# A state-space stage's weights loaded and prepared one stage earlier, between the last two products of a spiking stage

## The chip, the cores and the metric

One core of one Trainium2 chip. The metric is the device time of one execution in microseconds; the kernel before took 2295.32 us (median of three runs, 2286.49 to 2296.2). Engines: TensorE (PE), VectorE (DVE), ScalarE (ACT), GpSimd (POOL) and SyncE (SP), whose queue issues the DMAs here.

## The reference, cut to what matters

The reference runs eight sub-layers on x of shape (2, 1024, 128), each as x + f(layernorm(x)). Stages 1 to 3 are these:

```python
x = x + _L0_ffn_ref(_layernorm(x, axis=-1), L0_ffn_W_fc, L0_ffn_W_proj)          # stage 1
x = x + _L0_attn_b_ref(_layernorm(x, axis=-1), ...)                               # stage 2
x = x + _L0_ffn_ref(_layernorm(x, axis=-1), L0_ffn_W_fc, L0_ffn_W_proj)          # stage 3

# spiking feed-forward
h = jnp.square(jax.nn.relu(jnp.einsum('bsd,fd->bsf', x, W_fc)))
y = jnp.einsum('bsf,df->bsd', h, W_proj)
# five steps of mem = 0.9 mem + y - reset; the mean number of spikes is returned

# state-space stage
xn = resid * jax.lax.rsqrt(jnp.mean(resid * resid, -1, keepdims=True) + EPS) * norm_w
skip = jnp.einsum('bld,ed->ble', xn, skip_w)
x = jnp.einsum('bld,ed->ble', xn, in_w)
x = jax.nn.silu(conv_b + sum((xp[:, k:k + L, :] * conv_w[:, k] for k in range(K))))
delta = jax.nn.softplus(jnp.einsum('ble,re->blr', x, wd1) @ wd2.T + wd2_b)
Bt, Ct = einsum(x, wb), einsum(x, wc);  A = -jnp.exp(A_log)
# scan over time, then (y + x * W_D) * silu(skip), times out_w, plus resid
```

## The kernel before, in words

All eight stages run on one core, in order. X, the residual stream, stays in SBUF as 16 tiles of 128 tokens (2 batches of 1024). Each engine has one instruction stream, written by hand, which takes the stages in order; a stage has a function for each engine (`s1_pe`, `s1_act`, `s1_dve`, ...), and semaphores tie them. `x_done` counts finished pieces of X: 12 when stage 1 is done. An engine never goes past a wait, so what stands behind a wait in its stream waits too.

A stage begins with a layer norm (`ln_dve`, `ln_pool`, `ln_pe`, `ln_act`). VectorE takes the statistics of the 16 tiles (L148, L152), GpSimd makes rstd (L179, L180; for stage 2 a second one, L186 to L189), VectorE normalizes (L157, and L166 in stage 2), TensorE transposes four tiles at a time (L198), and ScalarE and VectorE split the result into a high and a low part, XH and XL, so that three matmuls (`mm3`, L46 to L48) give an fp32 product.

Stage 1, the spiking feed-forward, goes over four chunks of 512 tokens. For each chunk `s1_pe` makes four up-projections (mm3 into banks 2 and 3), ScalarE takes relu, VectorE squares (L894), and `down` (L853, 16 matmuls in the program, 32 in the trace, where each of these fp32 matmuls shows twice) makes the down-projection into bank 4 or 5, one chunk behind: down(k, 2) follows the up-projections of chunk 3, and down(k, 3) closes the stage. VectorE turns the product into a count of spikes with five compare instructions, which write a result that the next one reads (`spikes`, L878 to L881), and adds it to X (L885). Its last two counts, spikes(2) and spikes(3), follow each other. Banks 0 and 1 belong to the layer norm, and 6 and 7 are not used in stage 1.

Stage 2 prepares its weights before its layer norm. SyncE waits for `x_done` 12 (L1197) and issues fifteen loads (L1200 to L1215), all counted by `s2_w`. TensorE waits for all fifteen, transposes in_w, skip_w, wd1, wd2, A_log, out_w, wb and wc (15 transposes, L1281 to L1291, banks 2 to 4). ScalarE copies the results to SBUF (L1393 to L1402, one of them Exp for A; `s2_wc` counts 8). VectorE waits for all eight and takes the low parts of in_w and skip_w (L1500, L1501). Only then does each engine's stream come to the layer norm. GpSimd's `s2_consts` makes `spread` in stage 1 after its rstd (L1228, L1230), waits for `x_done` 12 and makes `gather` and some zeros (L1235 to L1241), waits for `s2_wc` 8 for one more memset (L1243), and goes to the layer norm. After the norm come the input projections (IN_SEQ), the convolution (L1511, L1513), the step sizes and 64 scans (L1560).

SBUF is shared by all stages through arenas: `tf(...)` cuts buffers from AF in order, `tr(...)` from AR, and every stage starts at 0. Stage 1 uses the first 7680 words of AF and the first 1024 of AR (fcT, the up-projection weights).

Of the kernel before, what the change touches and what calls it, by code (L numbers as in the profile page):

```python
# [14 lines left out]
P = 128  # L15
# [39 lines left out]
def build(nc, a, out, upto=8):  # L55

    ctx = ExitStack()
    with ctx:
# [762 lines left out]
        def s1_load(q, s):  # L821
            q.wait_ge(x_done, X_AFTER[s])
            q.dma_start(wfc_raw, a["L0_ffn_W_fc"].rearrange("(c p) d -> p c d", p=P)).then_inc(s1_w, 16)
            q.dma_start(wpj_raw, a["L0_ffn_W_proj"]).then_inc(s1_w, 16)

        def s1_pe(pe, s):
            k = s // 2
            pe.wait_ge(s1_w, 32 * (k + 1))
            for c in range(FF):
                pe.transpose(bank(2)[:, P * c:P * c + P], wfc_raw[:, c, :], ident[:, :])  # L830
            for c in range(FF):
                ins = pe.transpose(bank(3)[:, P * c:P * c + P], wpj_raw[:, P * c:P * c + P], ident[:, :])
            ins.then_inc(s1_wT, 1)
            ln_pe(pe, s)
            pe.wait_ge(s1_flo, k + 1)
            for i in range(4):
                pe.wait_ge(ln_lo, 4 * s + i + 1)
                for c in range(FF):
                    n = 16 * k + 4 * i + c
                    wait(pe, s1_h, n - 1)  # L840
                    mm3(pe, bank(2 + n % 2), (fcT[0][:, P * c:P * c + P], fcT[1][:, P * c:P * c + P]),
                        xt(512 * i, 512)).then_inc(s1_z, 1)
                if i:
                    down(pe, k, i - 1)
            down(pe, k, 3)
# [11 lines left out]
        def s1_act(act, link, s):  # L857
# [5 lines left out]
            for n in range(16 * k, 16 * k + 16):  # L863
                act.wait_ge(s1_z, n + 1)
                wait(act, s1_h, n - 1)
                act.activation(ffr[:, n % 2, :], bank(2 + n % 2), ACT.Relu).then_inc(s1_r, 1)

        def s1_dve(dve, link, s):
# [19 lines left out]
            for i in range(4):  # L888
# [7 lines left out]
                if i:  # L896
                    spikes(i - 1)
            spikes(3)
# [209 lines left out]
        tf, tr = carver(AF, AF_WORDS), carver(AR, AR_USED)  # L1108
        sw_raw = tf(EC, D)
# [17 lines left out]
        xp_a = tf(EC, L + 8)  # L1127
        dl = [tf(EC, L), tf(EC, L)]
        bbs = [tf(L), tf(L)]
        ccs = [tf(L), tf(L)]  # L1130
# [65 lines left out]
        def s2_load(q, s):  # L1196
            q.wait_ge(x_done, X_AFTER[s])  # L1197
# [17 lines left out]
            q.dma_start(gain[:, 2:3], a["L1_attn_a_beta"].rearrange("a b (p c) -> p (a b c)", c=1)).then_inc(s2_w, 16)  # L1215
            for b in range(B):
# [61 lines left out]
        def s2_pe(pe, s):  # L1278
            pe.wait_ge(s2_w, 16 * (N2W + 1))
            for c in range(EC):  # L1280
                pe.transpose(bank(2)[:, P * c:P * c + P], iw_raw[:, c, :], ident[:, :])  # L1281
                pe.transpose(bank(2)[:, 256 + P * c:256 + P * c + P], sw_raw[:, c, :], ident[:, :])
            for c in range(EC):
                pe.transpose(bank(3)[:, DT * c:DT * c + DT], wd1_raw[0:DT, P * c:P * c + P], ident[0:DT, 0:DT])
                pe.transpose(bank(3)[0:DT, P + P * c:2 * P + P * c], wd2_raw[:, c, :], ident[:, :])
            pe.transpose(bank(3)[:, 384:384 + EC * NG], al_raw[0:EC * NG, :], ident[0:EC * NG, 0:EC * NG])
            for c in range(EC):
                pe.transpose(bank(4)[:, P * c:P * c + P], ow_raw[:, P * c:P * c + P], ident[:, :])
                pe.transpose(bank(4)[:, 256 + NS * c:256 + NS * c + NS], wb_raw[0:NS, P * c:P * c + P],
                             ident[0:NS, 0:NS])  # L1290
                ins = pe.transpose(bank(4)[:, 320 + NS * c:320 + NS * c + NS], wc_raw[0:NS, P * c:P * c + P],  # L1291
                                   ident[0:NS, 0:NS])
            ins.then_inc(s2_wT, 1)
            ln_pe(pe, s)
# [95 lines left out]

        def s2_act(act, link, s):
            act.wait_ge(s2_wT, 1)
            act.activation(inT[0], bank(2)[:, 0:256], ACT.Copy).then_inc(s2_wc, 1)  # L1393
            act.activation(skT[0], bank(2)[:, 256:512], ACT.Copy).then_inc(s2_wc, 1)
            act.activation(wcat[:, :, 0:DT], bank(3)[:, 0:P].rearrange("p (c r) -> p c r", c=EC),
                           ACT.Copy).then_inc(s2_wc, 1)
            act.activation(wd2T[0:DT], bank(3)[0:DT, P:P + E2], ACT.Copy).then_inc(s2_wc, 1)
            link(act.activation(negA, bank(3)[:, 384:384 + EC * NG], ACT.Exp))
            act.activation(negA, negA, ACT.Copy, scale=-1.0).then_inc(s2_wc, 1)
            act.activation(owT, bank(4)[:, 0:256].rearrange("p (c d) -> p c d", c=EC), ACT.Copy).then_inc(s2_wc, 1)  # L1400
            for lo, o in ((DT, 256), (DT + NS, 320)):
                act.activation(wcat[:, :, lo:lo + NS], bank(4)[:, o:o + EC * NS].rearrange("p (c n) -> p c n", c=EC),  # L1402
                               ACT.Copy).then_inc(s2_wc, 1)
# [93 lines left out]

        def s2_dve(dve, link, s):
            dve.wait_ge(s2_wc, 8)
            dve.tensor_tensor(inT[1], bank(2)[:, 0:256], f32(inT[0]), ALU.subtract).then_inc(s2_wl, 1)  # L1500
            dve.tensor_tensor(skT[1], bank(2)[:, 256:512], f32(skT[0]), ALU.subtract).then_inc(s2_wl, 1)  # L1501
# [756 lines left out]
```

## Time and profile before

| | |
|---|---|
| median of three runs | 2295.32 us (2286.49, 2295.32, 2296.2) |
| the profiled execution | 2285.96 us, of which the span of the trace is 2284.2 us |
| TensorE busy | 1869.8 us (82%) |
| VectorE busy | 1675.7 us (73%) |
| ScalarE busy | 1107.3 us (48%) |
| GpSimd busy | 1022.5 us (45%) |
| mean granted TensorE clock | 0.919 of full speed |

Times in the trace are microseconds from the span's start. A row of the chain gives start, duration and what it was ("SPq" is the SyncE queue issuing, "DMA" a transfer from issue to landing, "issue" time without a named wait). A row of the timeline gives start, duration, engine, line, operation, output <- input, count, and in brackets how long the engine had been idle and what ended that. Durations of one instruction can overlap the next one's, since they are pipelined.

### The profile page before, as it was taken

How to read it: one execution, taken by the hardware profiler on the slowest of the kernel's cores; microseconds unless marked ns; L12 is line 12 of the kernel's file. 1: busy time of each engine (PE TensorE's matmuls, PEld its weight loads, DVE VectorE, ACT ScalarE, POOL GpSimd, SP SyncE). 2: the span in 40 equal slices, each digit the busy share in tenths (PEclk: the TensorE clock that was granted, in tenths of full speed). 3: DMA queues.
4: the chain of work that ended last, by engine and by line, in shares of the span. 5: the costliest groups of instructions: out<-in, count | busy, mean ns of one | idle time of the engine just before them, and what ended most of it. 6: DMA issues, size and time to landing. Idle time of an engine off the chain costs nothing.

```text
span 2284.2 us, 32109 instructions
## 1 busy us (share of the span) xinstructions
PE 1869.8 (82%) x12288; PEld 1210.5 (53%) x12288; DVE 1675.7 (73%) x2158; ACT 1107.3 (48%) x1830; POOL 1022.5 (45%) x382
## 2 busy tenths in 40 slices
PE   7988999854888885559999977788878777499998
PEld 5444444343444444447777754455555455377776
DVE  4655556255899985547777689999999999467666
ACT  2344445421634322115555566666676766355554
POOL 3476767411277750110000048788888999300000
PEclk8898999876999997669999999899999999699999
DMA  2112111000200000011010000000000000100000
GB/s 70 29 38 48 29 29 29 1 10 11 37 0 0 1 1 10 5 47 42 15 37 19 1 1 1 1 1 1 2 1 2 1 2 1 42 28 28 14 1 19
DMA packets 34014, 37.53 MB, mean 16 GB/s; under 512 B 5763, under 2 KB 21382, under 8 KB 33862
## 3 DMA queue, kind: packets, MB, share of 16 engines
q1 hardware_dynamic: 33334, 34.43, 6.0%
q8 instruction: 98, 1.61, 0.3%
q10 hardware_dynamic: 528, 1.05, 0.2%
q14 instruction: 54, 0.44, 0.1%
HBM read 19.48 MB, written 1.05 MB: 9 GB/s over the span
## 4 chain that ended last, share of the span: by engine, by line
PE 40%; issue 19%; DVE 19%; POOL 14%; ACT 4%; DMA 2%; SPq 1%; POOLq 0%; DVEq 0%; ACTq 0%; PEldq 0%
PE ps L46 9%; PE ps L47 8%; PE ps L48 7%; DVE negm L2122 7%; POOL AF L685 6%; POOL hc L1274 3%; POOL AF L1274 3%; PE ps L489 2%; PE ps L473 2%; PE ps L514 1%; DVE AF L2129 1%; PE ps L853 1%; POOL AR_plain L1982 1%; DVE AR L1063 1%; DVE AR L1057 1%
## 5 line engine op out<-in xcount | busy, mean ns | idle before, releaser
L1083 DVE TENSOR_TENSOR AF<-ps,AF 128x512 f32<-128x512 f32 x256 | 176.9, 691 | 182.8 <-ACT AF L1037 181.9
L2122 DVE TENSOR_REDUCE negm<-ps 128x64 bf16<-128x1024 f32 x256 | 302.4, 1220 | 11.3 <-PE ps L1999 11.2
L685 POOL TENSOR_TENSOR AF<-AF 128x2048 f32<-128x2048 f32 (+3 forms) x73 | 234.2, 3209 | 153.8 <-ACT AF L625 147.8
L46 PE MATMUL ps<-XH,AR 128*128 128x512 f32 x616 | 257.1, 417 | 35.1 <-DVE AF L894 18.1
L1037 ACT ACTIVATE AF<-ps 128x512 f32<-128x512 f32 x256 | 152.9, 597 | 260.6 <-PE ps L48 258.6
L1982 POOL TENSOR_TENSOR AR_plain<-AF 128x2048 f32<-128x2048 f32 x64 | 261.8, 4092 | 38.2 <-ACT AF L2076 37.4
L2096 ACT ACTIVATE AF<-ps 128x1024 f32<-128x1024 f32 x192 | 196.5, 1023 | 146.6 <-PE ps L2008 144.8
L47 PE MATMUL ps<-XL,AR 128*128 128x512 f32 x616 | 248.0, 403 | 0.0
L48 PE MATMUL ps<-XH,AR 128*128 128x512 f32 x616 | 247.3, 402 | 0.0
L2008 PE MATMUL ps<-negm,ident_bf 128*128 128x512 bf16 x512 | 161.0, 397 | 96.3 <-DVE negm L2122 96.1
L625 ACT ACTIVATE AF<-ps 128x512 f32<-128x512 f32 (+1 forms) x304 | 155.6, 576 | 146.0 <-PE ps L476 82.8
L2129 DVE TENSOR_REDUCE AF<-AF 128x128 f32<-128x2048 f32 x96 | 219.1, 2283 | 0.5 <-ACT AF L2096 0.5
L1063 DVE TENSOR_TENSOR AR<-AF,AR 128x512 fp32r<-128x512 f32 x256 | 174.5, 682 | 0.8 <-ACT AR L1049 0.7
L46 PEld LDWEIGHTS ps<-XH,AR 128*128 128x128 f32 x616 | 119.7, 194 | 76.4 <-DVE AF L894 22.0
L1049 ACT ACTIVATE AR<-AF 128x512 fp32r<-128x512 f32 x256 | 159.8, 624 | 0.4 <-DVE AF L1083 0.2
L1999 PE MATMUL ps<-AF_rounded,AR 128*128 128x256 f32 x704 | 149.9, 337 | 0.8 <-ACT AF L2096 0.8
L1560 DVE TENSOR_TENSOR_SCAN AF<-ps,AF 128x1024 f32<-128x1024 f32 x64 | 146.6, 2291 | 2.2
L1486 ACT ACTIVATE ps<-ps,AF 128x1024 f32<-128x1024 f32 x64 | 69.6, 1088 | 148.4 <-PE ps L1342 148.4
L1982 POOL TENSOR_TENSOR hc<-AF 128x2048 f32<-128x2048 f32 x32 | 131.0, 4093 | 12.7 <-ACT AF L2076 12.1
L755 DVE TENSOR_REDUCE AF<-ps 128x1 f32<-128x384 f32 (+3 forms) x176 | 103.5, 637 | 43.8 <-PE ps L517 43.4
L48 PEld LDWEIGHTS ps<-XH,AR 128*128 128x128 f32 x616 | 120.0, 195 | 27.4
L47 PEld LDWEIGHTS ps<-XL,AR 128*128 128x128 f32 x616 | 120.2, 195 | 23.5
(309 smaller groups left out, 3948.2 us busy)
## 6 DMA issues: line engine op xcount, KB each, us to landing
AR<-AR SPq DMA_DIRECT2D x96, 128.0 KB, 2.4
AF<-in_L_ffn_Wg_dram SPq DMA_DIRECT2D x19, 256.0 KB, 2.7
AF<-in_L_ffn_Wu_dram SPq DMA_DIRECT2D x19, 256.0 KB, 3.0
AF<-in_L_ffn_Wd_dram SPq DMA_DIRECT2D x19, 256.0 KB, 3.8
AF<-AF SPq DMA_DIRECT2D x16, 64.0 KB, 2.4
AF<-AR_plain SPq DMA_DIRECT2D x16, 64.0 KB, 2.4
out_dram<-X SPq DMA_DIRECT2D x1, 1024.0 KB, 5.1
AF<-in_L_attn_a_Wq_dram SPq DMA_DIRECT2D x1, 512.0 KB, 4.0
```

Source lines behind the costliest of these rows:

```text
L46: pe.matmul(out, ah, bh, start=start, stop=False)
L47: pe.matmul(out, ah, bl, start=False, stop=False)
L48: return pe.matmul(out, al, bh, start=False, stop=stop)
L685: pool.tensor_tensor(zacc[u % 2][:, :, c0:512], zacc[u % 2][:, :, c0:512], pt[t % 4][:, :, 0:w], ALU.add).then_inc(s0_zp, 1)
L1049: act.activation(mhh[:, m % 3, :], mh[:, m % 3, :], ACT.Copy).then_inc(m_hh, 1)
L1063: dve.tensor_tensor(mhl[:, m % 3, :], mh[:, m % 3, :], f32(mhh[:, m % 3, :]), ALU.subtract).then_inc(m_hl, 1)
L1083: dve.tensor_tensor(mh[:, m % 3, :], bank(2 + m % 2), msg[:, m % 3, :], ALU.mult).then_inc(m_h, 1)
L1982: pool.tensor_tensor(p6[m % 3].rearrange("p (j q i) -> p j q i", j=HJ, i=2), e6[m % 4].rearrange("p (j q i) -> p j q i", j=HJ, i=2), w6i[: ...
L2008: ins = pe.matmul(bank(2 * (j % 3) + h).rearrange("p (j q i) -> p j q i", j=4, i=2), ident_bf[:, :], negm6[:, j % 4, :].unsqueeze(1).unsqu ...
L2096: act.activation(o[:, :, q0:q0 + 2 * SUB], bank(2 * (j % 3), 2).rearrange("p (j c) -> p j c", j=HJ), ACT.Exp).then_inc(s6_e, 1)
L2122: dve.tensor_reduce(negm6[:, j % 4, :], bank(2 * (j % 3), 2).rearrange("p (j q i) -> p q j i", j=HJ, i=2), mybir.AxisListType.XY, ALU.max, ...
L2129: dve.tensor_reduce(z6[:, m % 2, :], e6[m % 4].rearrange("p (j q i) -> p q j i", j=HJ, i=2), mybir.AxisListType.XY, ALU.add).then_inc(s6_z ...
```

## The change

The fifteen loads move into a function `s2_load_weights`, which SyncE calls in stage 1 right behind that stage's own two loads. The transposes move into `s2_weights_pe`, which TensorE runs between down(k, 2) and down(k, 3) of stage 1, into banks 6, 7 and 0. The copies move into `s2_weights_act`, behind ScalarE's sixteenth relu of stage 1. The two splits move into `s2_weights_dve`, between spikes(2) and spikes(3). Stage 3, the second spiking stage, calls none of them. Four large buffers of stage 2 (xp_a, dl, bbs, ccs) are cut from AF first, so that the weights lie behind all that stage 1 uses. TensorE waits for `s2_wc` 8 before stage 2's layer norm writes bank 0. The number and shape of the instructions stay the same.

```diff
@@ s1_load
             q.dma_start(wpj_raw, a["L0_ffn_W_proj"]).then_inc(s1_w, 16)
+            if s == 1:
+                s2_load_weights(q)
@@ s1_pe
                 if i:
                     down(pe, k, i - 1)
+            if s == 1:
+                s2_weights_pe(pe)
             down(pe, k, 3)
@@ s1_act
                 act.activation(ffr[:, n % 2, :], bank(2 + n % 2), ACT.Relu).then_inc(s1_r, 1)
+            if s == 1:
+                s2_weights_act(act, link)
@@ s1_dve
                 if i:
                     spikes(i - 1)
+            if s == 1:
+                s2_weights_dve(dve)
             spikes(3)
@@ buffers of stage 2
         tf, tr = carver(AF, AF_WORDS), carver(AR, AR_USED)
+        xp_a = tf(EC, L + 8)
+        dl = [tf(EC, L), tf(EC, L)]
+        bbs = [tf(L), tf(L)]
+        ccs = [tf(L), tf(L)]
         sw_raw = tf(EC, D)
...
         gather = tf(4, 32)
-        xp_a = tf(EC, L + 8)
-        dl = [tf(EC, L), tf(EC, L)]
-        bbs = [tf(L), tf(L)]
-        ccs = [tf(L), tf(L)]
@@ s2_load
-        def s2_load(q, s):
-            q.wait_ge(x_done, X_AFTER[s])
+        def s2_load_weights(q):
...
             q.dma_start(gain[:, 2:3], a["L1_attn_a_beta"].rearrange("a b (p c) -> p (a b c)", c=1)).then_inc(s2_w, 16)
+
+        def s2_load(q, s):
             for b in range(B):
@@ s2_pe
-        def s2_pe(pe, s):
+        def s2_weights_pe(pe):
             pe.wait_ge(s2_w, 16 * (N2W + 1))
             for c in range(EC):
-                pe.transpose(bank(2)[:, P * c:P * c + P], iw_raw[:, c, :], ident[:, :])
-                pe.transpose(bank(2)[:, 256 + P * c:256 + P * c + P], sw_raw[:, c, :], ident[:, :])
+                pe.transpose(bank(6)[:, P * c:P * c + P], iw_raw[:, c, :], ident[:, :])
+                pe.transpose(bank(6)[:, 256 + P * c:256 + P * c + P], sw_raw[:, c, :], ident[:, :])
...
             ins.then_inc(s2_wT, 1)
+
+        def s2_pe(pe, s):
+            pe.wait_ge(s2_wc, 8)
             ln_pe(pe, s)
@@ s2_act
+        def s2_weights_act(act, link):
+            act.wait_ge(s2_wT, 1)
+            act.activation(inT[0], bank(6)[:, 0:256], ACT.Copy).then_inc(s2_wc, 1)
...
         def s2_act(act, link, s):
-            act.wait_ge(s2_wT, 1)
-            act.activation(inT[0], bank(2)[:, 0:256], ACT.Copy).then_inc(s2_wc, 1)
...
             ln_act(act, link, s)
@@ s2_dve
+        def s2_weights_dve(dve):
+            dve.wait_ge(s2_wc, 8)
+            dve.tensor_tensor(inT[1], bank(6)[:, 0:256], f32(inT[0]), ALU.subtract).then_inc(s2_wl, 1)
+            dve.tensor_tensor(skT[1], bank(6)[:, 256:512], f32(skT[0]), ALU.subtract).then_inc(s2_wl, 1)
+
         def s2_dve(dve, link, s):
-            dve.wait_ge(s2_wc, 8)
-            dve.tensor_tensor(inT[1], bank(2)[:, 0:256], f32(inT[0]), ALU.subtract).then_inc(s2_wl, 1)
-            dve.tensor_tensor(skT[1], bank(2)[:, 256:512], f32(skT[0]), ALU.subtract).then_inc(s2_wl, 1)
             ln_dve(dve, link, s)
```

On VectorE, from the third chunk's last compare on, the order was this (`s1_y` counts down-projections, `s2_wc` ScalarE's copies; the line numbers are those of the kernel before):

```order
L881 SCALAR_TENSOR_TENSOR AF<-ps,AF 128x512 [waits chain_dve]
L885 SCALAR_TENSOR_TENSOR X<-AF,X 128x512 [waits s1_yc]
L878 TENSOR_SCALAR AF<-ps 128x512 [waits s1_y]
L880 SCALAR_TENSOR_TENSOR AF<-ps,AF 128x512 [waits chain_dve] x3
L881 SCALAR_TENSOR_TENSOR AF<-ps,AF 128x512 [waits chain_dve]
L885 SCALAR_TENSOR_TENSOR X<-AF,X 128x512 [waits s1_yc]
L1500 TENSOR_TENSOR AR<-ps,AR 128x256 [waits s2_wc,x_done]
L1501 TENSOR_TENSOR AR<-ps,AR 128x256
L148 BN_STATS stats<-X 128x6 x8
```

In the changed kernel, whose lines are numbered a little higher, the same place reads:

```order
L887 SCALAR_TENSOR_TENSOR AF<-ps,AF 128x512 [waits chain_dve]
L891 SCALAR_TENSOR_TENSOR X<-AF,X 128x512 [waits s1_yc]
L1514 TENSOR_TENSOR AR<-ps,AR 128x256 [waits s2_wc]
L1515 TENSOR_TENSOR AR<-ps,AR 128x256
L884 TENSOR_SCALAR AF<-ps 128x512 [waits s1_y]
L886 SCALAR_TENSOR_TENSOR AF<-ps,AF 128x512 [waits chain_dve] x3
L887 SCALAR_TENSOR_TENSOR AF<-ps,AF 128x512 [waits chain_dve]
L891 SCALAR_TENSOR_TENSOR X<-AF,X 128x512 [waits s1_yc]
L148 BN_STATS stats<-X 128x6 [waits x_done]
L148 BN_STATS stats<-X 128x6 x7
```

The two splits stand ahead of the last count now, and the statistics directly behind it. On TensorE, at the end of stage 1, the changed kernel has the transposes (L1290 to L1300) between the two down-projections (L857):

```order
L857 MATMUL ps<-AF 128x128 [waits s1_yc,s1_h]
L857 MATMUL ps<-AF 128x128 x15
L1290 MATMUL ps<-ident,AF 128x128 [waits s2_w]
L1291 MATMUL ps<-ident,AF 128x128
...
L1297 MATMUL ps<-ident,AF 128x128
L1298 MATMUL ps<-ident,AF 128x16
L1300 MATMUL ps<-ident,AF 128x16
L857 MATMUL ps<-AF 128x128 [waits s1_yc,s1_h]
L857 MATMUL ps<-AF 128x128 x15
```

Before, all fifteen stood behind the second of them.

## Rows read from the trace of the kernel before

**Rows 1.** The page, part 1: busy time of each engine.

```profile
PE 1869.8 (82%) x12288; PEld 1210.5 (53%) x12288; DVE 1675.7 (73%) x2158; ACT 1107.3 (48%) x1830; POOL 1022.5 (45%) x382
```

**Rows 2.** The chain that ended last, seam of stages 1 and 2 (start us, us, what).

```profile
536.28 0.70 DVE X L885
537.00 0.37 SPq L1200
...
544.06 2.06 DMA gain<-in_L_attn_a_beta_dram
...
546.16 0.47 PE ps L1281
...
550.32 0.38 ACT AR L1393
...
552.29 0.42 DVE AR L1500
...
553.04 1.56 DVE stats L148 x8
```

**Rows 3.** The chain, at the end of stage 1.

```profile
526.94 1.47 PE ps L853 x13
...
532.74 0.61 DVE AF L878
```

**Rows 4.** Timeline of TensorE, six places (in brackets: idle before it, what ended that).

```profile
520.29 0.80 PE L46 MATMUL ps<-XH,AR 128*128 128x512 f32 x1 [3.62 <-DVE AF L894]
...
523.01 8.95 PE L853 MATMUL ps<-AF 128*128 128x128 f32 x64
...
546.16 0.47 PE L1281 MATMUL ps<-ident,AF 128*128 128x128 f32 x1 [14.20 <-DMA gain<-in_L_attn_a_beta_dram]
...
547.21 0.18 PEld L1284 LDWEIGHTS ps<-ident,AF 64*128 64x128 f32 x1 [0.33 <-issue]
...
563.41 1.97 PE L198 MATMUL ps<-ident,XN 128*128 128x128 f32 x8 [13.13 <-DVE XN L166]
...
948.69 1.06 PE L1637 MATMUL ps<-ident,AF 128*128 128x128 f32 x8
```

**Rows 5.** Busy time: PE, PEld, DVE, ACT, POOL (count each), granted TensorE clock, DMA, GB/s.

```profile
523.00:525.00 2.00, 2.00 (x11) 1.98 (x10) 0.99 (x2) 0.60 (x1) 0.00 (x0) 0.50 0.02 4
...
527.00:529.00 2.00, 2.00 (x20) 2.00 (x19) 0.57 (x1) 0.00 (x0) 0.00 (x0) 1.00 0.00 0
...
547.00:551.00 4.00, 3.28 (x13) 1.73 (x11) 0.00 (x0) 0.69 (x3) 0.00 (x0) 0.50 0.00 0
```

**Rows 6.** Timeline: R's normalization in stages 1 and 2, a memset of GpSimd.

```profile
479.47 8.25 DVE L157 TENSOR_SCALAR R<-X,mv,rstd 128x128 f32<-128x128 f32 x16
...
481.55 1.81 POOL L1228 MEMSET hc<- 128x2048 f32 x1
...
557.51 4.36 DVE L157 TENSOR_SCALAR R<-X,mv,rstd 128x128 f32<-128x128 f32 x16
```

**Rows 7.** Busy time by stretch (columns as in rows 5), GpSimd at stage 2's start.

```profile
537.00:538.50 1.50, 0.00 (x0) 0.00 (x0) 0.00 (x0) 0.00 (x0) 0.97 (x5) 0.50 0.24 70
```

**Rows 8.** The line of the statistics, L148: duration ns min/median/max.

```profile
L148 DVE BATCH_NORM_STATS2 stats<-X x112: 257/276/294, 9.7 to 1975.7; 128x6 f32<-128x128 f32 x112
```

**Rows 9.** The chain: three loads of 256 KB, issue to landing.

```profile
468.24 3.41 DMA AF<-in_L_ffn_W_proj_dram
...
858.89 3.16 DMA AF<-in_L_ffn_W_proj_dram
...
998.18 3.43 DMA AF<-in_L_ffn_Wd_dram
```

**Rows 10.** Timeline of the SyncE queue: the first load behind the third of rows 9.

```profile
998.66 0.50 SPq L959 DMA_DIRECT2D AF<-in_L_ffn_Wg_dram  x1
```

**Rows 11.** Busy time by stretch (columns as in rows 5), two stretches of stage 5.

```profile
1260.00:1280.00 20.00, 20.00 (x80) 14.14 (x79) 15.67 (x23) 11.33 (x19) 0.00 (x0) 1.00 0.00 0
1280.00:1300.00 20.00, 20.00 (x85) 15.03 (x83) 11.13 (x16) 9.35 (x15) 0.00 (x0) 0.91 0.00 1
```

More of the change, by code:

```diff
@@ L1276, in s2_pool @@
                     ready(u // NG + 1, u % NG)
-        def s2_pe(pe, s):
+        def s2_weights_pe(pe):
             pe.wait_ge(s2_w, 16 * (N2W + 1))
             for c in range(EC):
-                pe.transpose(bank(2)[:, P * c:P * c + P], iw_raw[:, c, :], ident[:, :])
-                pe.transpose(bank(2)[:, 256 + P * c:256 + P * c + P], sw_raw[:, c, :], ident[:, :])
+                pe.transpose(bank(6)[:, P * c:P * c + P], iw_raw[:, c, :], ident[:, :])
+                pe.transpose(bank(6)[:, 256 + P * c:256 + P * c + P], sw_raw[:, c, :], ident[:, :])
             for c in range(EC):
-                pe.transpose(bank(3)[:, DT * c:DT * c + DT], wd1_raw[0:DT, P * c:P * c + P], ident[0:DT, 0:DT])
-                pe.transpose(bank(3)[0:DT, P + P * c:2 * P + P * c], wd2_raw[:, c, :], ident[:, :])
-            pe.transpose(bank(3)[:, 384:384 + EC * NG], al_raw[0:EC * NG, :], ident[0:EC * NG, 0:EC * NG])
+                pe.transpose(bank(7)[:, DT * c:DT * c + DT], wd1_raw[0:DT, P * c:P * c + P], ident[0:DT, 0:DT])
+                pe.transpose(bank(7)[0:DT, P + P * c:2 * P + P * c], wd2_raw[:, c, :], ident[:, :])
+            pe.transpose(bank(7)[:, 384:384 + EC * NG], al_raw[0:EC * NG, :], ident[0:EC * NG, 0:EC * NG])
             for c in range(EC):
-                pe.transpose(bank(4)[:, P * c:P * c + P], ow_raw[:, P * c:P * c + P], ident[:, :])
-                pe.transpose(bank(4)[:, 256 + NS * c:256 + NS * c + NS], wb_raw[0:NS, P * c:P * c + P],
+                pe.transpose(bank(0)[:, P * c:P * c + P], ow_raw[:, P * c:P * c + P], ident[:, :])
+                pe.transpose(bank(0)[:, 256 + NS * c:256 + NS * c + NS], wb_raw[0:NS, P * c:P * c + P],
                              ident[0:NS, 0:NS])
-                ins = pe.transpose(bank(4)[:, 320 + NS * c:320 + NS * c + NS], wc_raw[0:NS, P * c:P * c + P],
+                ins = pe.transpose(bank(0)[:, 320 + NS * c:320 + NS * c + NS], wc_raw[0:NS, P * c:P * c + P],
                                    ident[0:NS, 0:NS])
             ins.then_inc(s2_wT, 1)
+        def s2_pe(pe, s):
+            pe.wait_ge(s2_wc, 8)
             ln_pe(pe, s)
@@ L1389, in s2_pe @@
             project(1)
-        def s2_act(act, link, s):
-            act.wait_ge(s2_wT, 1)
-            act.activation(inT[0], bank(2)[:, 0:256], ACT.Copy).then_inc(s2_wc, 1)
[L1394 to L1403, printed above, removed]
+        def s2_weights_act(act, link):
+            act.wait_ge(s2_wT, 1)
+            act.activation(inT[0], bank(6)[:, 0:256], ACT.Copy).then_inc(s2_wc, 1)
+            act.activation(skT[0], bank(6)[:, 256:512], ACT.Copy).then_inc(s2_wc, 1)
+            act.activation(wcat[:, :, 0:DT], bank(7)[:, 0:P].rearrange("p (c r) -> p c r", c=EC),
+                           ACT.Copy).then_inc(s2_wc, 1)
+            act.activation(wd2T[0:DT], bank(7)[0:DT, P:P + E2], ACT.Copy).then_inc(s2_wc, 1)
+            link(act.activation(negA, bank(7)[:, 384:384 + EC * NG], ACT.Exp))
+            act.activation(negA, negA, ACT.Copy, scale=-1.0).then_inc(s2_wc, 1)
+            act.activation(owT, bank(0)[:, 0:256].rearrange("p (c d) -> p c d", c=EC), ACT.Copy).then_inc(s2_wc, 1)
+            for lo, o in ((DT, 256), (DT + NS, 320)):
+                act.activation(wcat[:, :, lo:lo + NS], bank(0)[:, o:o + EC * NS].rearrange("p (c n) -> p c n", c=EC),
+                               ACT.Copy).then_inc(s2_wc, 1)
+        def s2_act(act, link, s):
             ln_act(act, link, s)
```

## The prediction

> **What bounds the kernel now.** I read the page first. TensorE is busy for 82% of the span and VectorE for 73% [rows 1], so neither is full. What the change can be worth has to be read where it acts, at the seam between the first spiking stage (stage 1) and the state-space stage (stage 2).
>
> The chain of waits across that seam is the second view [rows 2]. Follow it as one path with nothing beside it. The last count of stage 1 ends at 536.98. The SyncE queue then issues fifteen small loads, the first at 537.00 and the last at 544.06, about 0.5 us apart, and the last lands 2.06 us after its issue. TensorE starts the fifteen transposes at 546.16. ScalarE's copies start at 550.32, and VectorE's two splits at 552.29. Only at 553.04 (552.96 by the timeline, where pipelined instructions overlap) do the layer norm's statistics of stage 2 begin. These statistics need X alone, which was complete at 536.98. They come late because VectorE takes its instructions in order and the splits stand ahead of them. So 552.96 - 536.98 = 15.98 us are weight preparation on the bare path.
>
> The third view is the end of stage 1, by the chain [rows 3] and by TensorE's timeline [rows 4]. The last two down-projections (L853) are one run of 64 matmuls from 523.01 to 531.96. VectorE's next count starts on the first product when its last matmul ends, at 528.41 (526.94 + 1.47), and the second product takes 3.55 us more. VectorE counts the third chunk from 528.43 to 532.74 and goes straight on with the fourth, whose product has been ready since 531.96. So TensorE has 0.78 us of slack there and no more.
>
> **What the change removes.** All fifteen loads, the transposes, the copies and the splits leave the seam: 15.98 us. A wait of VectorE on X's semaphore stays (the chain's steps show 0.02 to 0.04 us): 15.95 us.
>
> **What it adds to the end of stage 1.** TensorE now runs the transposes between the down-projections of chunks 2 and 3. Everything queued behind them on TensorE is the last down-projection, and for it VectorE's last count waits. Let T be their time.
> - T has no row at this place, so I bound it. [...] Eight full transposes of a later stage, behind busy matmuls, take 1.06 us, and eight of stage 2's norm, after an idle, 1.97 [rows 4]. The old run of fifteen holds five idle gaps where tiles change size: one of 0.33 us [rows 4] and four of 0.22. If all halves, T = 2.1; if the 1.21 us of gaps stay and the rest halves, (4.12 - 1.21) / 2 + 1.21 = 2.7. I take 2.5, with 2.1 and 4.12 as ends.
> - The last product is then ready at 528.4 + 2.5 + 3.55 = 534.5 instead of 531.96.
> - ScalarE, idle there, copies from 530.9 to 532.9 (1.97 us from 550.32 to 552.29); VectorE, free at 532.74, splits until 533.7 (0.75 us). The splits stand ahead of the last count, but end before its product comes, so they cost nothing. They would decide only with T under 1.5.
> - VectorE's last count starts at 534.5, where it started at 532.7: **1.8 us** lost. In general it is T less the slack of 0.78, plus 0.08 for the signal and for a start no longer overlapped: T - 0.7, so 1.4 to 3.4.
>
> **What moves on the queues.** SyncE issues the fifteen loads behind stage 1's two, between 468.8 and 476. Nothing else is due on that queue before stage 2's B and C rows near 586, and the weights are needed at 528.4, some 50 us after they land. The one thing they can touch is the load of W_proj, issued at 468.24, for which stage 1 waits 3.41 us. Nothing follows it there, nor at the later spiking stage, where the same load takes 3.16 [rows 9]. A load of the same size in the expert stage, with more loads issued from 0.5 us behind it, takes 3.43 [rows 9, 10]. So followers cost between 0 and 0.3; I take 0.
>
> GpSimd's set-up of stage 2 (L1235 to L1241, five instructions, 0.97 us of work [rows 7]) used to run beside an idle VectorE and now runs beside the first statistics. It matters because memsets have slowed VectorE here: R's normalization (L157, sixteen instructions) takes 8.25 us in stage 1, where a memset of 2048 columns starts beside it, and 4.36 in stage 2, where only GpSimd's eight-column arithmetic runs [rows 6]. The statistics never ran beside such work: all 112 take 257 to 294 ns [rows 8]. Bounds: 0 and 0.97. I take 0, since the statistics read one tensor and wait for nothing of GpSimd's; the row that would say otherwise is of another instruction. [...] GpSimd itself is done about 1.2 us after X, while eight statistics alone take 1.56 [rows 2] before it is asked for rstd.
>
> Moving the buffers inside the SBUF arena adds no instruction. ScalarE's Exp moves from beside copies to beside copies; the table loaded in stage 0 serves both. TensorE's clock in stage 2: before, it had idled 13.1 us when the norm's transposes began [rows 4], at a clock that was still 0.50 from the idle before; now it idles about 15 us. Both start low. When it rises again may differ by 1 us either way.
>
> **Sum.** 15.95 - 1.8 = 14.1 us saved, 0.6%. Every bound at its kind end gives 15.95 - 1.4 + 1 = 15.5; every one at its bad end 15.95 - 3.4 - 0.3 - 0.97 - 1 = 10.3. The profiled execution took 2285.96 (span 2284.2), and becomes 2271.9. The three timed runs are 2286.49, 2295.32 and 2296.2: two of them sit 10 us above the profiled one, and I know no cause for that in this one trace. Against their median, 2295.32 - 14.1 = **2281.2**, my forecast. That same scatter is why about 0.5% (11.5 us) is what a measurement of this kernel can tell from no change.
>
> **Rivals.**
> *The clock falls under the transposes.* In rows: T stays at 4.12, and the last down-projection runs like the 0.50 stretch at 523, 11 matmuls in 2.00 us [rows 5], so 32 take 5.8, not 3.55. The last count starts 4.12 + 2.25 - 0.7 = 5.7 us late, and 10.3 are saved: 2285.0, within 0.5%. For it: an idle of 3.62 us before 520.29 stands ahead of a stretch at 0.50 in this very stage [rows 4, 5]. Against: the eight transposes at 948.69 ran 1.06 us at full pace [rows 4]. [...]
> *W_proj is held by its followers.* If it lands only with the last of the fifteen (7.06 us of issues from 468.8, then 2.06), stage 1 starts at 477.9 instead of 471.64: 6.3 us lost, 7.8 saved, 2287.5. The expert stage's 3.43 speaks against it.
> *The gain is taken up later.* If some other wait, such as GpSimd's rstd or the selection semaphores, ended at 552.96 too, nothing would move: 2295. No wait in the seam's views names one.
> *Slower: low clock in the expert stages.* Place: stages 5 and 7, some 600 us with TensorE over 94% busy and a granted clock of 1.00 in nearly every 20 us [rows 11]. Price: each microsecond at 0.50 instead of 1.00 loses half a microsecond. One stretch already shows 0.91 (1.8 of 20 us of clock lost) [rows 11]. A start 14 us earlier could meet more such dips. It decides from 28 us of low clock on; with 80 us the loss is 40 - 14 = 26, so 2321. Unlikely: all other stretches from 1040 to 1280 are at 1.00.
>
> **Chances.** Forecast 0.68, clock under the transposes 0.17, W_proj held 0.07, taken up later 0.05, slower 0.03. Of the forecast's share four fifths land over 0.5%, since 14.1 stands only 2.6 above 11.5 and the runs scatter; of the clock rival a third. Faster by over 0.5%: 0.54 + 0.06 = 0.60. Slower: 0.03. The rest, 0.37, within 0.5%. The range: from 2268 (the profiled execution less 15.5, and 2 for the clock's phase) to 2289 (W_proj held, and 1.5). It leaves out the last two cases.
>
> **What the profile after would show.** Fifteen loads issued from 468.8 to 476 and landed by 478; the wait for W_proj still 3.2 to 3.6 us. The transposes right behind the run of L853's third chunk, in 2.1 to 2.7 us at a granted clock of 1.00; then 32 matmuls in about 3.6. An idle of about 1 us on VectorE between the splits and the last count. The statistics within 0.1 us of the last count's end, near 538.8, and the distance from there to the first convolution step (19.3 us before) unchanged. I am wrong if the last down-projection takes over 5 us, if stage 1 starts late, or if the statistics take over 294 ns each.

## The result and the profile after

Five runs of the changed kernel have a median of 2276.58 us (2272.72 to 2279.02), and five of the kernel before 2290.65 us (2286.49 to 2296.2). The ratio is 0.9936 with a 95% interval of 0.9912 to 0.9959: faster, by 0.64%, that is 14.7 us with an interval from 9.4 to 20.2. Gains in microseconds below come from such ratios, and differ a little from differences of medians. The profiled execution took 2272.72 us, its span is 2270.9.

The page's busy times, which answer to [rows 1], are nearly the same but for GpSimd's, which is 21 us less (more on that below), in a span 13.3 us shorter:

```profile
PE 1870.2 (82%) x12288; PEld 1208.2 (53%) x12288; DVE 1675.5 (74%) x2158; ACT 1107.8 (49%) x1830; POOL 1001.2 (44%) x382
```

The chain of waits from the last count of stage 1 on, which answers to [rows 2]:

```profile
538.75 0.70 DVE X L891
...
539.48 1.65 DVE stats L148 x8
```

Between X's last piece (538.75 + 0.70 = 539.45) and the statistics there is nothing left but 0.03 us. Before, 15.98 us stood there.

The end of stage 1, TensorE in the chain and then VectorE in the timeline, answers to [rows 3, 4]:

```profile
525.25 3.61 PE ps L857 x32
528.87 0.11 PE ps L1290
...
531.32 3.78 PE ps L857 x32
```

```profile
528.91 0.69 DVE L884 TENSOR_SCALAR AF<-ps 128x512 f32<-128x512 f32 x1 [2.29 <-PE ps L857]
...
533.26 0.42 DVE L1514 TENSOR_TENSOR AR<-ps,AR 128x256 fp32r<-128x256 f32 x1
...
535.13 0.69 DVE L884 TENSOR_SCALAR AF<-ps 128x512 f32<-128x512 f32 x1 [1.11 <-PE ps L857]
...
539.48 1.64 DVE L148 BATCH_NORM_STATS2 stats<-X 128x6 f32<-128x128 f32 x8
```

The fifteen transposes run from 528.87 to 531.32, which is T = 2.45 us. The down-projection behind them takes 3.78 us. VectorE has finished the third count before 533.26, makes the two splits, sits idle for 1.11 us and starts the last count at 535.13. From the start of the third count to that of the fourth it is 6.22 us, where it was 4.23 (528.43 to 532.66): the change costs 1.99 us there.

TensorE's granted clock in this place (the third number from the end; columns as in [rows 5]):

```profile
529.00:531.00 2.00, 2.00 (x12) 1.17 (x10) 1.93 (x3) 0.00 (x0) 0.00 (x0) 1.00 0.00 0
531.00:533.00 2.00, 2.00 (x18) 1.95 (x18) 1.90 (x4) 1.61 (x8) 0.00 (x0) 1.00 0.00 0
533.00:535.00 2.00, 2.00 (x19) 1.90 (x17) 0.98 (x3) 0.23 (x3) 0.00 (x0) 1.00 0.00 0
```

It is 1.00 through transposes and down-projection. The load that stage 1 waits for, and GpSimd beside the statistics, answer to [rows 9] and [rows 7, 8]:

```profile
470.37 3.30 DMA AF<-in_L_ffn_W_proj_dram
```

```profile
539.50 0.20 POOL L1244 MEMSET AF<- 128x128 f32 x1 [51.22 <-DVE X L891]
539.78 0.32 POOL L1245 TENSOR_SCALAR_AFFINE_SELECT AF<-AF 128x128 f32<-128x128 f32 x1
```

W_proj lands 3.30 us after its issue, with the fifteen loads behind it (3.41 before). The eight statistics at 539.48 take 1.64 us beside the memset and the selects, as they did alone (1.64 us at 552.96 in the kernel before).

For all that follows I use one distance, D: from the start of the third chunk's count to the first statistics of stage 2. For the changed kernel it holds every wait that the change removes or adds between engines; what lies outside it is looked at below. It was 552.96 - 528.43 = 24.53 us before and is 539.48 - 528.91 = 10.57 after, so the trace shows **13.96 us** saved.

Where the rest of the difference is can be read from the moments at which SyncE issues the W_fc loads of stages 1 and 3, the start of the third count and the first statistics (us, from the profiled executions):

| | stage 1's load | to the third count | D | statistics to stage 3's load | from there to the end |
|---|---|---|---|---|---|
| before | 467.80 | 60.63 | 24.53 | 305.50 | 1425.7 |
| changed | 469.94 | 58.97 | 10.57 | 304.47 | 1427.0 |
| changed, again | 468.18 | 58.90 | 10.57 | 303.80 | 1425.8 |

Outside D the three run the same instructions, except that the fifteen loads now stand in the second column. But not all of them take the same time, and here the change has a side effect that the prediction doesn't mention. GpSimd's 64 products in the state-space stage (groups by line: busy us, mean ns of one, then its idle time) were

```profile
L1274 POOL TENSOR_TENSOR hc<-AF 128x1024 f32<-128x1024 f32 x32 | 76.5, 2389 | 68.7 <-DMA AF<-AR_plain 44.2 <-DVE AF L1560 24.5
```

and are, with 1996 to 2000 ns in all eleven traces that have the buffers moved,

```profile
L1283 POOL TENSOR_TENSOR hc<-AF 128x1024 f32<-128x1024 f32 x32 | 63.9, 1998 | 79.2 <-DMA AF<-AR_plain 45.8 <-DVE AF L1576 33.4
```

(shown is one of two like groups of 32). Nine other products of GpSimd take 2.4 us instead of 2.0. One of the inputs, ccs, is among the four buffers that were cut from AF first. VectorE's 64 scans of that stage, the first and last start of which are the last figures before the semicolon, were spread over 234.2 us and are over 232.0:

```profile
L1560 DVE TENSOR_TENSOR_SCAN AF<-ps,AF x64: 2290/2291/2292, 606.9 to 841.1; 128x1024 f32<-128x1024 f32 x64
```

```profile
L1576 DVE TENSOR_TENSOR_SCAN AF<-ps,AF x64: 2290/2291/2291, 595.1 to 827.1; 128x1024 f32<-128x1024 f32 x64
```

In the other ten traces it is 231.2 to 232.3 us. So 2 to 3 us of gain seem to come from here, outside D. That is argued and not shown: there is a single trace of the kernel before, no run moved the buffers alone, and the chain from the products to the scans was not followed.

The rest of the differences goes both ways. The time to the third count, which the table puts at 60.63 us before and 58.97 after, is 60.5 in two other traces (the runs with products in place of transposes, below) that run the changed kernel's code up to there, so it is not the change. In the trace of the kernel before the clock stays at 0.50 into the third down-projection [rows 5], which takes 5.19 us against 3.61. Such parts differ from one execution to the next; that they make up the scatter of the times is my estimate.

### The profile page after: what moved, and what is told of

Its sections match the earlier page's. It is cut to its first block, busy times and chain, and to the rows that moved or that the text cites. A ratio compares the mean times of both kernels' runs of the same rounds, so it can differ in the third digit from the quotient of the medians.

```text
span 2270.9 us, 32109 instructions
## 1 busy us (share of the span) xinstructions
PE 1870.2 (82%) x12288; PEld 1208.2 (53%) x12288; DVE 1675.5 (74%) x2158; ACT 1107.8 (49%) x1830; POOL 1001.2 (44%) x382
## 3 DMA queue, kind: packets, MB, share of 16 engines
q8 instruction: 98, 1.61, 0.3%
## 4 chain that ended last, share of the span: by engine, by line
PE 46%; DVE 20%; issue 19%; POOL 8%; ACT 4%; DMA 1%; SPq 1%; DVEq 0%; POOLq 0%; ACTq 0%; PEldq 0%
PE ps L46 9%; PE ps L48 7%; PE ps L47 7%; DVE negm L2138 7%; PE ps L489 3%; PE ps L473 3%; PE ps L514 2%; POOL AF L685 2%; PE ps L522 2%; POOL AF L1283 2%; POOL hc L1283 1%; PE ps L857 1%; DVE AF L2145 1%; POOL AR_plain L1998 1%; DVE AR L1071 1%
```

## The experiments

Ten runs, for five questions. All of them have the buffers moved.

**Is each step on the path worth its length?** The first run moves the loads alone.

```diff
@@ s1_load
+            if s == 1:
+                s2_load_weights(q)
@@ s2_pe
         def s2_pe(pe, s):
+            pe.wait_ge(x_done, X_AFTER[s])
             pe.wait_ge(s2_w, 16 * (N2W + 1))
```

> Only the fifteen loads are moved into stage 1; transposes, copies and splits stay at the head of stage 2, behind X's last piece. Measure: D, from the start of the third chunk's count (first compare) to the first statistics of stage 2; it is 24.53 us before (552.96 - 528.43) and 10.57 with the whole change (539.48 - 528.91). Theory (the seam is a bare serial path, each of its steps worth its own length): the issues and the landing go, 537.00 to 546.12, and 4.12 + 1.97 + 0.75 stay, so D = 15.4, and the time is some 9 us under before, 5 over the whole change. Rival (the loads alone were the gain, the rest would hide behind VectorE's counts or the layer norm anyway): D = 10 to 11. If TensorE still has the high clock after 5 us of idle, D is 13.8.

Chain and timeline:

```profile
536.81 0.48 PE ps L1285
...
540.96 0.39 ACT AR L1397
```

```profile
528.21 0.69 DVE L880 TENSOR_SCALAR AF<-ps 128x512 f32<-128x512 f32 x1 [2.26 <-PE ps L855]
...
543.62 1.63 DVE L148 BATCH_NORM_STATS2 stats<-X 128x6 f32<-128x128 f32 x8
```

D is 543.62 - 528.21 = 15.41, against 15.4 expected, so 9.12 us are saved, the loads' own length. The granted clock has fallen while TensorE idled for 5.06 us: it is 1.00 up to 534, 0.87 from 534 to 535 and 0.50 from 535 on. The transposes take 4.15 us (536.81 to 540.96), as before (4.12) and not 2.45. The timed ratio is 0.9944 (0.9926 to 0.9962, medians 2277.88 and 2290.92), 12.8 us, more than D gives but with D's 9.1 just inside the interval (8.7 to 17).

The second run puts the transposes behind the last product and the splits behind the last count.

```diff
-            if s == 1:
-                s2_weights_pe(pe)
             down(pe, k, 3)
+            if s == 1:
+                s2_weights_pe(pe)
@@ s1_dve
-            if s == 1:
-                s2_weights_dve(dve)
             spikes(3)
+            if s == 1:
+                s2_weights_dve(dve)
```

> The changed kernel with the transposes behind the last down-projection instead of in front of it, and the two splits behind the last count. Theory (in the changed kernel TensorE's transposes delay the last count by about 2 us, since only 0.78 us of slack stood there): both counts run back to back again (8.55 us), transposes and copies hide beside them, and only the splits' 0.75 us stay on the path: D = 9.3 against 10.57, so 1.2 us under the changed kernel. Rival (the last count was late for another reason, such as the clock or the semaphore): D stays at 10.5 or more, or 11.3 with the splits added.

VectorE's timeline:

```profile
527.55 0.69 DVE L884 TENSOR_SCALAR AF<-ps 128x512 f32<-128x512 f32 x1 [2.27 <-PE ps L857]
...
531.78 0.68 DVE L884 TENSOR_SCALAR AF<-ps 128x512 f32<-128x512 f32 x1
...
536.01 0.42 DVE L1514 TENSOR_TENSOR AR<-ps,AR 128x256 fp32r<-128x256 f32 x1
...
536.68 1.64 DVE L148 BATCH_NORM_STATS2 stats<-X 128x6 f32<-128x128 f32 x8
```

The counts run back to back again (4.23 us from 527.55 to 531.78), and D is 9.13. So the changed kernel's 1.99 us were indeed the last down-projection waiting behind the transposes, and 0.67 us of splits is all that this order leaves on the path. The time is 2271.74 us (2264.3 to 2279.85), ratio 0.9915 (0.9885 to 0.9945); the interval is too wide to tell it from the changed kernel, so the 1.44 us between the two are D's alone.

**Can it be free?** The third puts every piece where its engine idles: the transposes before the third up-projection of the last chunk, the splits before the third count.

```diff
                     n = 16 * k + 4 * i + c
+                    if s == 1 and i == 3 and c == 2:
+                        s2_weights_pe(pe)
                     wait(pe, s1_h, n - 1)
@@ s1_dve
+                if s == 1 and i == 3:
+                    s2_weights_dve(dve)
                 if i:
                     spikes(i - 1)
```

> The changed kernel with the same work put into idle time: transposes in front of the third up-projection of the last chunk, where TensorE waits 3.62 us for VectorE; ScalarE's copies behind its last relu as now; the splits in front of the third chunk's count, where VectorE waits for the down-projection. Theory (idle time of each engine is where the work costs nothing): D = 8.6, both counts back to back and the statistics right behind them, 2 us under the changed kernel and 16 under before. Since TensorE no longer idles 3.6 us there, the clock may not fall before the last up-projections, which could take up to 3 us more off in front of D. Rival (whatever is taken from TensorE's wait comes back as a later VectorE): the distance from the fourth squaring of the third chunk to the third chunk's count grows by 2.5 us and nothing is won.

Timeline of TensorE and VectorE:

```profile
526.47 0.79 PE L46 MATMUL ps<-XH,AR 128*128 128x512 f32 x1 [1.17 <-DVE AF L900]
...
529.19 8.93 PE L857 MATMUL ps<-AF 128*128 128x128 f32 x64
...
531.82 0.42 DVE L1514 TENSOR_TENSOR AR<-ps,AR 128x256 fp32r<-128x256 f32 x1 [1.06 <-ACT AF L1414]
...
534.59 0.69 DVE L884 TENSOR_SCALAR AF<-ps 128x512 f32<-128x512 f32 x1 [2.01 <-PE ps L857]
...
543.17 1.64 DVE L148 BATCH_NORM_STATS2 stats<-X 128x6 f32<-128x128 f32 x8
```

TensorE's idle of 3.62 us shrinks to 1.17, the splits end at 532.57 in VectorE's wait, and D is 543.17 - 534.59 = 8.58: both counts back to back and nothing else. But transposes and splits now stand in front of D, which can't show what they cost there. The third up-projection starts 0.74 us after VectorE's first squaring of that chunk, as in the changed kernel, so TensorE's wait does take in the transposes. The rival's own distance, from the third chunk's fourth squaring to its count, is 17.11 us, against 15.74 in the changed kernel, 17.17 in the kernel before, and 16.13 in the next version, which has the same order. So it did not grow by 2.5 us, and it goes with the clock: in this trace the first down-projection runs at 0.50 from 529.19 to 532 and at 0.71 in the microsecond after, as in the trace of the kernel before, where 523 to 526 is at 0.50 and the next microsecond at 0.78. From stage 1's load to the statistics this trace has 69.25 us, the changed kernel 69.54 and the second run 68.12; that the third order is better than the second is therefore not shown. The hope for the clock did not come true: it was 0.88 from 525 to 526, at 0.50 through the up-projections from 526.47 on, and rose to 1.00 by 533, during the first down-projection, which took 5.4 us in this execution. Whether transposes in the wait make that more frequent is open. The time is 2271.4 us (2268.26 to 2275.3), ratio 0.9913 (0.9897 to 0.9929). It can't be told from the second run, as 0.55 us of difference in D would let one expect.

The fourth adds to it a later start of GpSimd's memset and select.

```diff
-            pool.wait_ge(x_done, X_AFTER[s - 1])
+            pool.wait_ge(ln_lo, 4 * s)
             link(pool.memset(hc[:, :, :], 0.0))
```

> The version with transposes, copies and splits in idle time, and besides GpSimd's memset and select for stage 2 held back until stage 1's layer norm is through (its low parts written), so that they run beside the up-projections and squarings. Theory (memset and select cost stage 1's normalization 8.25 - 4.36 = 3.9 us, on the path; squarings read one SBUF tensor and one PSUM bank and don't mind): L157 of stage 1 takes 4.4 us, D stays 8.6, and the time falls 3.9 us under that version, to about 2267 against 2291 before. Rival (the squarings are slowed instead): their 0.69 us each grows beside the memset, and less than 2 us are won.

VectorE's and GpSimd's timeline of stage 1, against [rows 6]:

```profile
480.45 4.35 DVE L157 TENSOR_SCALAR R<-X,mv,rstd 128x128 f32<-128x128 f32 x16
...
489.44 0.69 DVE L900 SCALAR_TENSOR_TENSOR AF<-ps,AF 128x512 f32<-128x512 f32 x1 [0.59 <-ACT AF L870]
...
491.82 0.69 DVE L900 SCALAR_TENSOR_TENSOR AF<-ps,AF 128x512 f32<-128x512 f32 x1 [0.41 <-ACT AF L870]
```

```profile
488.91 1.80 POOL L1237 MEMSET hc<- 128x2048 f32 x1 [6.28 <-DVE XL L172]
490.87 2.88 POOL L1239 TENSOR_SCALAR_AFFINE_SELECT AR<-hc 128x2048 fp32r<-128x2048 f32 x1
```

```profile
524.39 0.69 DVE L884 TENSOR_SCALAR AF<-ps 128x512 f32<-128x512 f32 x1 [0.61 <-PE ps L857]
...
532.97 1.64 DVE L148 BATCH_NORM_STATS2 stats<-X 128x6 f32<-128x128 f32 x8
```

L157 takes 4.35 us instead of 8.25, and the squarings beside the memset and the select keep their 0.69. D is 8.58. It has the lowest median: 2267.81 us (2259.43 to 2273.26), ratio 0.9892 (0.9875 to 0.991), 24.7 us under the kernel before by these runs; the steps in the trace give 15.95 + 3.9 = 19.9. Its interval overlaps that of the version without the late memset, so the 3.9 us themselves are shown by the trace and not by the times.

**Does GpSimd hold up the statistics?** The term that I took as 0 of 0.97.

```diff
-            pool.wait_ge(x_done, X_AFTER[s - 1])
+            pool.wait_ge(x_done, X_AFTER[s])
             link(pool.memset(hc[:, :, :], 0.0))
```

> The changed kernel with GpSimd's memset of 2048 columns (1.81 us) and its select (2.88 us), which in stage 1 run beside VectorE's normalization L157, held back until X is done, so that they run beside the statistics of stage 2. Theory (statistics are not held up by GpSimd's memsets; the normalization is): the eight statistics take 1.64 us as in every run, and stage 1's L157 falls from 8.25 us to 4.36. Rival (a memset blocks any VectorE instruction that reads SBUF): the statistics beside it take 3 to 6 us. In both the rstd of stage 2 comes some 3.5 us late, since GpSimd is busy until 545.6, and takes back what stage 1 wins.

Timeline of GpSimd, then of VectorE:

```profile
540.40 1.80 POOL L1237 MEMSET hc<- 128x2048 f32 x1 [52.31 <-DVE X L891]
542.35 2.88 POOL L1239 TENSOR_SCALAR_AFFINE_SELECT AR<-hc 128x2048 fp32r<-128x2048 f32 x1
```

```profile
540.37 1.64 DVE L148 BATCH_NORM_STATS2 stats<-X 128x6 f32<-128x128 f32 x8
...
548.45 4.24 DVE L157 TENSOR_SCALAR R<-X,mv,rstd 128x128 f32<-128x128 f32 x16 [3.55 <-POOL rstd L180]
```

The eight statistics take 1.64 us under a memset of 1.80, and the next eight 1.61 under the select. Stage 1's L157 takes 4.36. So the term is 0, and the same memset and select together cost the normalization 3.9 us. The normalization of stage 2 then waits 3.55 us for rstd, as expected; the single time was 2276.81 us.

**Does the clock fall under transposes?** My strongest rival. The transposes four times over:

```diff
             pe.wait_ge(s2_w, 16 * (N2W + 1))
-            for c in range(EC):
+            for _ in range(4):
+                for c in range(EC):
...
```

> The changed kernel with the fifteen transposes issued four times over, same data into the same banks, between the last two down-projections. Question: does TensorE's granted clock fall under a longer stretch of transposes? If transposes keep the clock up as matmuls do, they take 4 x 2.45 = 9.8 us at 1.00, the down-projection behind them 3.6 to 3.8, and D = 10.57 + 7.35 = 17.9. If they don't count for the clock, the granted clock falls to 0.50 within the stretch: between 9.8 and 16.5 us for the transposes, 5.8 to 7 for the down-projection, D between 20 and 27.

Busy time by stretch (columns as in [rows 5]), and TensorE's timeline:

```profile
531.00:533.00 2.00, 2.00 (x13) 1.33 (x12) 0.18 (x1) 0.00 (x0) 0.00 (x0) 1.00 0.00 0
533.00:535.00 2.00, 2.00 (x10) 1.29 (x10) 0.00 (x0) 0.00 (x0) 0.00 (x0) 0.61 0.00 0
```

```profile
526.66 0.27 PE L1291 MATMUL ps<-ident,AF 128*128 128x128 f32 x1
...
531.32 0.33 PE L1298 MATMUL ps<-ident,AF 128*128 128x128 f32 x1
...
533.44 0.48 PE L1298 MATMUL ps<-ident,AF 128*128 128x128 f32 x1
...
538.94 6.09 PE L857 MATMUL ps<-AF 128*128 128x128 f32 x32
```

It does: the transposes start at 526.66, the one of L1298 takes 0.33 us at 531.32 and 0.48 at 533.44, 6.8 us after the start; the granted clock goes to 0.50 there (0.73 from 533 to 534, 0.50 from 534 to 535), and the down-projection behind takes 6.09 us. D is 22.55 (549.42 - 526.87), in the range of the second theory. The stretch holds small tiles and gaps: only 6 of each 15 transposes have full size (128x128), full ones in a row start 0.11 us apart and those with 64 rows or columns 0.20 to 0.23, and from 527 to 533 weights are loaded for 3.84 of 6.00 us. But was it that they are transposes? The same 60 as ordinary fp32 matmuls against the identity:

```diff
+            def product(out, src, one):
+                return pe.matmul(out, src, one, start=True, stop=True)
...
-                    pe.transpose(bank(6)[:, P * c:P * c + P], iw_raw[:, c, :], ident[:, :])
+                    product(bank(6)[:, P * c:P * c + P], iw_raw[:, c, :], ident[:, :])
```

> As the run with the transposes issued four times over, but each of the 60 is written as an ordinary fp32 matmul against the identity, of the same shape and into the same place. In that run the granted clock was 1.00 for some 6.7 us of transposes and 0.50 from 533.4 on, and the down-projection behind them took 6.1 us. Theory (it is the transposes as such that don't keep the clock up): with matmuls the granted clock stays at 1.00 throughout, and the down-projection behind takes 3.6 to 3.9. Rival (it was the small tiles and the gaps between tile sizes that left TensorE too little busy): the clock falls to 0.50 within the stretch again, and the down-projection takes 5.8 to 6.3. The stretch itself is longer either way, since an fp32 matmul shows as two instructions: 13 to 18 us at 1.00.

The same two views:

```profile
541.00:543.00 2.00, 2.00 (x12) 1.73 (x12) 0.00 (x0) 0.00 (x0) 0.00 (x0) 0.80 0.03 8
543.00:545.00 2.00, 2.00 (x10) 1.92 (x9) 0.00 (x0) 0.00 (x0) 0.00 (x0) 0.50 0.00 0
```

```profile
528.48 23.17 PE L1289 MATMUL ps<-ident,AF 128*128 128x128 f32 x120
551.59 5.87 PE L857 MATMUL ps<-AF 128*128 128x128 f32 x32
```

The clock falls here too, some 14 us in (1.00 from 541 to 542, 0.60 in the microsecond after, 0.50 from 543 on), and the down-projection takes 5.87. Here 48 of the 120 instructions have full size, and from 529 to 542 weights are loaded for 10.34 of 13.00 us. That speaks against the theory and left it open, since it came later than under the transposes. The last two runs take away the small tiles: 96 full transposes, and as a control 48 full matmuls (96 instructions), in front of the fifteen. If transposes as such bring the clock down, it has to fall under the 96, which are more than the 60 it fell under. If the mix did, it stays at 1.00 under both, and the down-projection stays near the changed kernel's 3.78 us.

```diff
             pe.wait_ge(s2_w, 16 * (N2W + 1))
+            for r in range(96):
+                pe.transpose(bank(6)[:, P * (r % 4):P * (r % 4) + P], iw_raw[:, r % 2, :], ident[:, :])
```

> Two earlier runs left it open why the clock fell: it fell under 60 transposes after 6.7 us, and under 60 ordinary matmuls of the same shapes after 14 us. Both stretches hold small tiles and gaps. Here 96 more transposes, all of full size (128 x 128) and without a gap, stand in front of the fifteen, behind the down-projection. [...]

> The control of the run with 96 full transposes: 48 ordinary fp32 matmuls of full size against the identity, two instructions each, so 96 instructions of the same shape in the same place. [...] If the clock falls here too, what matters is the shape of the work (128 columns, a weight load each), not whether it is a transpose.

TensorE's timeline of the first, then of the second:

```profile
526.54 10.64 PE L1290 MATMUL ps<-ident,AF 128*128 128x128 f32 x96
...
539.56 3.84 PE L857 MATMUL ps<-AF 128*128 128x128 f32 x32
```

```profile
531.90 10.88 PE L1290 MATMUL ps<-ident,AF 128*128 128x128 f32 x96
...
545.16 3.84 PE L857 MATMUL ps<-AF 128*128 128x128 f32 x32
```

Both keep the full clock: 10.64 and 10.88 us for 96 instructions, 0.11 us from one to the next, with weights loaded for 10.00 of 10.00 us (527 to 537 and 532 to 542), 3.84 us for the down-projection, and the granted clock of every stretch between is 1.00. So the clock stayed up under full transposes as under full matmuls, for as long as tried: that transposes as such bring it down is refuted here. What is left as the likely cause is the mix with small tiles and the gaps between them, which fills the stretch in both runs that fell and only its last 2.5 us in these two. For transposes the comparison is direct, 6.8 us of mix against 10.64 us of full ones. For ordinary matmuls it is weaker, since the fall came after 14 us and the 96 full instructions end after 10.88. Each of the four is a single execution.

**How far do times and D hold?** The changed kernel once more:

> The changed kernel itself once more, on the chip and in the rounds of the others, to see what its gain is worth and how far D holds from run to run. By the steps in its trace it saves 13.5 to 14 us at the seam: ratio 0.9938 to 0.9942. D = 10.6 if the clock is at 1.00 when the first of the last two down-projections ends; a clock that is still at 0.50 there would add up to 2 us for the transposes and 2.5 for the down-projection.

VectorE's timeline:

```profile
527.08 0.69 DVE L884 TENSOR_SCALAR AF<-ps 128x512 f32<-128x512 f32 x1 [2.30 <-PE ps L857]
...
537.65 1.64 DVE L148 BATCH_NORM_STATS2 stats<-X 128x6 f32<-128x128 f32 x8
```

D is 10.57 again, to the hundredth. The times were 2270.74 us (2268.93 to 2277.16), ratio 0.9917 (0.9904 to 0.993), so this time 19 us under before, where the first five runs gave 14.7. The step by step saving is the same in both. The expected ratio, 0.9938 to 0.9942, was missed: the interval is a gain of 16 to 22 us, and D's 13.96 lies outside it.

That is no single case. Set beside D, the timed gains are larger in all six sets of repeated runs: 14.7 against 13.96 and 19.0 against 13.96 for the changed kernel, 12.8 against 9.1, 19.5 against 15.4, 19.9 against 15.95 for the first three runs above, and 24.7 against 19.9 (D plus L157) for the one with the late memset. The shorter scans would account for 2 to 3 us of it. The rest stays open.

## Why the prediction was right

It forecast 14.1 us of gain and 2281.2 us; 14.7 and 2276.58 were measured, and D shows 13.96. The mechanism is confirmed term by term in the trace. That the timed gain came so near is in part luck: its interval is 9.4 to 20.2 us, the second set of runs gave 19.0, and it holds something that the sum left out (the buffers, below). The same holds for the forecast of more than 0.5%: 0.64% is the estimate, but the interval begins at 0.41%.

- **What is removed, 15.95 us.** Right: nothing but 0.03 us is left between X and the statistics. The run with the loads alone splits it: 9.12 us of loads, the rest transposes, copies and splits.
- **The cost at the end of stage 1, 1.8 us.** It was 1.99. T was 2.45 of 2.5 taken. The end of 4.12 us is its time at the old place, 546.16 to 550.32 less the signal's 0.04 [rows 2], at a granted clock of 0.50 [rows 5]; the run with the loads alone has 4.15 at 0.50, and at the new place it ran at 1.00. The down-projection behind it took 3.78 instead of 3.55. That the transposes ahead of the last product cause the cost is shown by the run that puts them behind it: the two counts are 4.23 us apart again.
- **The loads and W_proj, 0.** Right (3.30 against 3.41).
- **GpSimd beside the statistics, 0 of 0.97.** Right, and it stays 0 with a memset of 1.8 us. My reason for 0, that the statistics read one tensor, was an estimate when I made it. The runs show which instructions are held up beside memset and select and which are not: L157's tensor_scalar instructions take 8.25 us instead of 4.35, eight statistics 1.64 as alone, a squaring 0.69 as alone. What sets them apart was not tried.
- **Moving the buffers, nothing.** The prediction says that it adds no instruction, and leaves it at that. With the buffers moved, instructions that were there took another time: 64 products of GpSimd 2.00 us instead of 2.39, and the scans' stretch is 2 to 3 us shorter. This term of the sum was missing; it is not isolated by a run.
- **ScalarE's Exp, nothing.** Right. A table load of 1.28 us starts at 1.73 us in the kernel before and at 1.72 in the changed one, and the next not until 576.30 and 563.75, long after the copies and the Exp: none came in with the Exp's new place.
- **The clock in stage 2, up to 1 us either way.** From the statistics to the first convolution step it was 19.8 us (539.48 to 559.27), 0.4 more than before; to the first scan it was 55.59 against 53.93, 1.7 more, so the bound of 1 us was too narrow if this is the clock. The shorter scans took it back.
- **The base.** The forecast in microseconds hung on the median of three runs, 2295.32. With five runs it was 2290.65, and 2290.65 - 14.1 = 2276.6. The 4.6 us by which the forecast is off are that base. I should have put the base between the two clusters of the runs shown.
- **The clock rival (0.17).** It did not happen at T = 2.45 us, nor under the 96 full-size transposes in 10.64 us. But the danger was real, by the runs that fell: under the same fifteen four times over the granted clock went to 0.50, at a cost of 2.3 us for the product behind (6.09 against 3.78). How many times over they would still have been safe was not tried between one and four.
- **The other rivals** (W_proj held, gain taken up, low clock in the expert stages) show nothing in the trace. The part from stage 3's load on took 1427.0 us against 1425.7.

## What to carry to other kernels

Preparation at the head of a stage that needs nothing of the stage before was worth its full length here, 15.95 us, once it had left the in-order streams at that place; read the worth of each step from the chain. Then place it by idle rows of each engine, not merely earlier: ahead of a product that another engine waits for it cost 1.99 us, behind it 0.67, and in the waits nothing that the traces could tell from the clock's own swing. A distance inside the trace shows what one step is worth: here it repeated to 0.01 us where the medians of the same kernel moved by 6. But ask what it leaves out. With the buffers moved, 64 products took 2.00 us instead of 2.39 outside the distance, and only a comparison of the groups by line showed it.

## What the runs showed of the hardware

The granted clock stayed at 1.00 under 96 full-size transposes in a row (10.64 us). Under a long mix of full and small ones it fell to 0.50, after 6.8 us as transposes and after 14 us as ordinary matmuls. Behind the 96 the down-projection took 3.84 us, as behind 48 ordinary matmuls (10.88 us), and behind the two mixes 6.09 and 5.87. Whether tile size or the gaps between sizes decide was not separated, and each is one execution.

A memset of 2048 columns and a select on GpSimd (1.81 and 2.88 us) lengthened sixteen tensor_scalar instructions on VectorE from 4.35 to 8.25 us, and left eight statistics (1.64 us) and the squarings (0.69 us each) beside them as they were.

GpSimd's product of two tensors of 128x1024 took 2.39 us with the stage's buffers cut in the old order and 2.00 in the new one (64 of them, all eleven traces of the new order alike), while nine other products went from 2.0 to 2.4. That the places decide, and by what, was not tried apart.
